# Second half of a two-layer gated model: routed tiles in place of dense experts, and row gathers spread over the whole batch

## The chip, the cores and the metric

The kernel runs on one core of a Trainium2 chip. The metric is the device time of one execution in microseconds. Everything is float32.

## The reference, cut to what matters

Eight batches of 512 tokens of width 256 go through two layers, each a gated cross attention to 1024 context rows and a gated feed-forward part. The first half of the kernel computes layer 0's attention and is not touched. The second half computes the rest:

```python
# layer 0, feed-forward: 4 heads pick 8 rows each from a table of 4096 hidden rows
s1, s2 = q1 @ sk1.T, q2 @ sk2.T                # 128 scores each, per head
# top 16 of each, the best 8 of the pair sums, softmax over them: probs, eidx
hg  = H_all[eidx]                              # 512 x 4 x 8 rows of 128
act = gelu(einsum('nhkf,nf->nhk', hg, x_proj)) * probs
x   = x + tanh(g) * (einsum('nhk,nhkf->nf', act, hg) @ Wv / 4)
# layer 1, attention: relu in place of softmax
x = x + tanh(g) * relu((relu(qp @ kp.T) / 16 + mask) @ vp)
# layer 1, feed-forward: router picks 2 of 8 experts, one shared expert for all tokens
scores = x @ router                            # 512 x 8, top 2 kept, gates = sigmoid
mid, sw = (x * gate_e) @ w_in[e], (x * gate_e) @ w_sw[e]     # 256 -> 512
out = shared(x) + sum_e (silu(mid) * sw) @ w_out[e]          # 512 -> 256
```

An expert's weights are three matrices of 512 KB.

## The kernel before

The kernel is written engine by engine, with explicit semaphores. Each engine has one program order, and `wait_ge` holds everything behind it on that engine. The second half is `keys_and_layer1` (from line 984). It loops over the batches; batch b computes layer 1 of batch b and, beside it, the table picks and the feed-forward part of layer 0 ("keys") of batch b + 1.

A batch before the change goes as follows.

1. Statistics of x_next (`RowNorm.statistics`, L692 and L696), power on GpSimd (`power`, L701 and L704), `apply` (L710), then values, transposed x, queries and the key scores of the next batch (L1524, L1548, L1554).
2. Eight key tiles of attention: scores (L1614) into two banks, VectorE's relu and mask into `logits` (L1461), and the sums with the values into ps_o (L1571). Between them VectorE makes the lists of the best eight (`lists`, L1301 and L1305) and the choice of rows (`choose`, L1325 to L1364, in eight pieces).
3. x is updated (L1471), normed again, and the router's scores (L1559) give the two experts (`route`).
4. 36 blocks: the shared expert and all 8 experts over all 512 tokens, four blocks of 128 hidden columns each. A block is `expert_products` (L1586, two products into ps_a and two into ps_b), silu on ScalarE (L1261), the product on VectorE (`hid`, L1489), and `expert_sums` (L1571) into ps_o. For each expert VectorE multiplies x by that expert's gates (`gated`, L1431), which come through DRAM, so that tokens that did not choose it count zero. SP loads each expert's three matrices again in every batch, two experts ahead.
5. Beside the 36 blocks run the gathers: GpSimd's `gather` (L1172) issues 128 indirect transfers, each of 128 rows of 512 B, in 8 halves of 16, into two slots of `rows`. VectorE's `combine` works on one half in four quarters, one behind each block: the product with the projection (L1374), the reduction to dots (L1379), the weights and the product with them (L1384, L1386), the sum over rows (L1390). The gelu of the dots is ScalarE's (L1229). Then the sums are transposed (L1530), multiplied with the output matrix (L1535) and added to x_next (L1399).

GpSimd's order in a batch is: power, power, wait for the chosen rows, 128 gathers. A startup ahead of batch 0 prepares that batch's picks.

## Time and profile before

| | |
|---|---|
| three runs | 4515.47, 4520.4, 4520.73 us, median 4520.4 |
| the profiled execution | 4520.25 us, of which the span of its instructions is 4518.6 |
| TensorE, VectorE, GpSimd, ScalarE busy | 89%, 60%, 53%, 29% of the span |
| granted TensorE clock, mean | 0.951 of full |
| first half, second half | to about 2094 us, and from there |
| DMA | 284.67 MB; the three expert matrices are 3 x 64 transfers of 512 KB |

Times are microseconds from the span's start. An idle time in brackets is that of the engine just before the instruction, with what ended it. One float32 matmul shows as two records, and the end of a matmul is modelled, so the distance of two starts says more than a duration. L numbers are lines of the kernel.

### The profile page before, as it was taken

To read this page: it belongs to the slowest core of one execution; us is meant where nothing else is said; L and a number is where in the kernel's file an instruction comes from. 1 tells how busy PE (TensorE), PEld (TensorE's weight loads), DVE (VectorE), ACT (ScalarE), POOL (GpSimd) and SP (SyncE) were. 2 spreads that over 40 slices of the span, in tenths; PEclk is the share of its full clock that TensorE was granted. 3 is DMA by queue.
4 is the path that set the end of the run, shared out by engine and by line. 5 is a ranking of instruction groups with operands and counts; after the bars stand their busy time and mean duration, and the time that the engine had idled before them with its cause. 6 is when DMAs were issued, how large, how long until landed. Compare 5 with 4: busy or idle time off the path is not lost.

```text
span 4518.6 us, 42649 instructions
## 1 busy us (share of the span) xinstructions
PE 4002.2 (89%) x13088; PEld 1903.8 (42%) x13088; DVE 2693.9 (60%) x3975; ACT 1305.3 (29%) x1744; POOL 2401.0 (53%) x1628
## 2 busy tenths in 40 slices
PE   7999999999999999976049999999999999999999
PEld 2232323223232323233025555555555555555555
DVE  4848576675858485655555565655656556565521
ACT  3434343443434343422012222222222222222211
POOL 5647474756656574722727637275372754727400
PEclk9999999999999999988579999999999999999999
DMA  2010110101010100024226526246262562627411
GB/s 95 19 34 19 29 25 17 40 15 38 14 38 19 38 19 19 19 79 133 44 62 84 113 66 123 76 87 118 60 125 78 100 115 62 110 79 101 103 40 68
DMA packets 148049, 284.67 MB, mean 63 GB/s; under 512 B 28256, under 2 KB 68640, under 8 KB 145504
## 3 DMA queue, kind: packets, MB, share of 16 engines
q0 software_dynamic: 35072, 79.76, 14.6%
q1 hardware_dynamic: 112656, 202.79, 14.4%
q8 instruction: 81, 1.33, 0.1%
q14 instruction: 96, 0.79, 0.1%
q10 hardware_dynamic: 144, 0.00, 0.0%
HBM read 231.98 MB, written 16.91 MB: 55 GB/s over the span
## 4 chain that ended last, share of the span: by engine, by line
POOL 19%; PE 16%; issue 8%; DVE 7%; DMA 2%; ACT 1%; DVEq 0%; SPq 0%; POOLq 0%; ACTq 0%
POOL s_rows L1172 19%; PE s_ps_o L1571 5%; PE s_ps_a L1586 4%; PE s_ps_b L1586 3%; DMA s_rows<-hidden_table,s_expert_at 2%; PE s_ps_m L1554 1%; PE s_ps_m L1524 1%; DVE s_acc L1390 1%; DVE s_best_at L1305 1%; PE s_ps_a L1614 1%; PE s_ps_m L1548 1%; DVE s_best L1301 1%; DVE s_top_at L1334 0%; DVE s_logits L1461 0%; DVE s_norm_normed L710 0%
## 5 line engine op out<-in xcount | busy, mean ns | idle before, releaser
L1172 POOL DMA_INDIRECT s_rows<-hidden_table,s_expert_at x1024 | 1174.9, 1147 | 366.6 <-issue 338.7
L496 DVE TENSOR_SCALAR s_probs<-ps_scores 128x1024 f32<-128x1024 f32 x512 | 619.2, 1213 | 446.3 <-PE ps_scores L615 401.5
L375 ACT ACTIVATE s_probs<-s_probs 128x1024 f32<-128x1024 f32 x512 | 541.3, 1057 | 908.5 <-DVE s_probs L496 907.4
L1571 PE MATMUL s_ps_o<-s_w_out,s_logits 128*128 128x256 f32 x2304 | 574.6, 395 | 91.2 <-DVE s_logits L1489 91.2
L615 PE MATMUL ps_scores<-s_query,s_krope 64*128 64x512 f32 x2048 | 582.0, 647 | 24.2 <-DVE s_probs L496 13.6
L1571 PEld LDWEIGHTS s_ps_o<-s_w_out,s_logits 128*128 128x128 f32 x2304 | 451.9, 198 | 288.2 <-DVE s_logits L1489 136.5
L629 PE MATMUL ps_av<-s_probs,s_v 128*64 128x512 f32 x2048 | 551.2, 619 | 0.5 <-ACT s_probs L375 0.5
L280 POOL TENSOR_TENSOR s_pool_prob_sum<-s_pool_prob_sum,s_probs 128x1024 f32<-128x1024 f32 x192 | 452.8, 2358 | 83.4 <-ACT s_probs L375 69.6
L1586 PE MATMUL s_ps_a<-s_xg,s_w_in 128*128 128x512 f32 x1024 | 488.9, 601 | 0.0
L1586 PE MATMUL s_ps_b<-s_xg,s_w_sw 128*128 128x512 f32 x1024 | 481.4, 593 | 0.0
L1261 ACT ACTIVATE s_logits<-s_ps_a 128x512 f32<-128x512 f32 x288 | 172.1, 598 | 868.3 <-PE s_ps_b L1586 867.6
L1489 DVE TENSOR_TENSOR s_logits<-s_logits,s_ps_b 128x512 f32<-128x512 f32 x288 | 196.9, 684 | 363.0 <-ACT s_logits L1261 362.9
L701 POOL TENSOR_TENSOR s_norm_rstd<-s_norm_meanvar,epsilon 128x4 f32<-128x4 f32 x24 | 4.7, 197 | 761.9 <-DVE s_norm_meanvar L696 761.9
L1374 DVE TENSOR_TENSOR s_prod<-s_rows,s_proj 128x2048 f32<-128x2048 f32 x64 | 146.8, 2294 | 408.3 <-DMA s_rows<-hidden_table,s_expert_at 408.0
L259 POOL TENSOR_TENSOR s_krope<-s_kraw,s_cosT 128x1024 f32<-128x1024 f32 x64 | 156.7, 2448 | 433.5 <-ACT s_kraw L354 433.5
L615 PEld LDWEIGHTS ps_scores<-s_query,s_krope 64*128 64x128 f32 x2048 | 157.0, 187 | 443.4 <-issue 304.9
L1586 PEld LDWEIGHTS s_ps_b<-s_xg,s_w_sw 128*128 128x128 f32 x1024 | 195.2, 191 | 244.9 <-issue 244.9
L478 DVE RECIPROCAL s_recip<-s_recip 128x128 f32<-128x128 f32 x256 | 237.8, 937 | 76.2 <-ACT s_recip L352 76.2
L629 PEld LDWEIGHTS ps_av<-s_probs,s_v 128*64 128x64 f32 x2048 | 108.6, 136 | 365.8 <-issue 289.0
L1586 PEld LDWEIGHTS s_ps_a<-s_xg,s_w_in 128*128 128x128 f32 x1024 | 198.0, 196 | 139.3 <-issue 126.0
L564 PE MATMUL ps_misc<-s_wkv,s_ctxT 128*128 128x512 f32 x512 | 241.0, 609 | 0.7 <-ACT s_v L347 0.7
L574 PE MATMUL ps_misc<-s_ctxT,s_wkv 128*128 128x512 f32 x512 | 238.1, 609 | 2.1 <-ACT s_latT L343 1.2
(167 smaller groups left out, 4772.3 us busy)
## 6 DMA issues: line engine op xcount, KB each, us to landing
s_kswap<-s_kraw SPq DMA_DIRECT2D x256, 128.0 KB, 2.3
s_w_in<-in_w_in SPq DMA_DIRECT2D x64, 512.0 KB, 5.1
s_w_sw<-in_w_sw SPq DMA_DIRECT2D x64, 512.0 KB, 6.4
s_w_out<-in_w_out SPq DMA_DIRECT2D x64, 512.0 KB, 8.1
s_rows<-hidden_table,s_expert_at POOLq DMA_INDIRECT x1024
s_gates_all<-gates_by_expert SPq DMA_DIRECT2D x64, 256.0 KB, 7.0
s_context<-in_ctx POOLq DMA_DIRECT2D x8, 1024.0 KB, 5.3
s_ctxT<-in_ctxT SPq DMA_DIRECT2D x8, 1024.0 KB, 4.8
```

What stands on the lines that cost most here:

```text
L280: nc.gpsimd.tensor_tensor(pool_sum[:], pool_sum[:], p, ALU.add).then_inc(pool_added, 1)
L375: nc.scalar.activation(p, p, ACT.Exp, scale=SCALE).then_inc(exp_done, 1)
L478: ins = nc.vector.reciprocal(recip[:, c], recip[:, c])
L496: nc.vector.tensor_scalar(probs[:, i % PROB_SLOTS, :], ps_s[i % SCORE_SLOTS][:], CLIP / SCALE, -CLIP / SCALE, ALU.min, ALU.max).then_inc(c ...
L564: ins = nc.tensor.matmul(out[:], ctxT[:, c, kt * P:(kt + 1) * P], wkv[:, c, INNER + h * HALF:INNER + (h + 1) * HALF], start=c == 0, stop=c ...
L574: ins = nc.tensor.matmul(out[:], wkv[:, c, t * P:(t + 1) * P], ctxT[:, c, h * HALF:(h + 1) * HALF], start=c == 0, stop=c == DC - 1)
L615: ins = nc.tensor.matmul(ps_s[i % SCORE_SLOTS][:, a * SEQ:(a + 1) * SEQ], krope[head, t % K_SLOTS, kt * P:(kt + 1) * P], query[head, t % 2 ...
L629: ins = nc.tensor.matmul(ps_av[t % 2][DHEAD * a:DHEAD * (a + 1), :], v[:, kt, col:col + DHEAD], probs[:, i % PROB_SLOTS, a * SEQ:(a + 1) * ...
L1172: nc.gpsimd.indirect_dma_start(out=rows[:, u % 2, k, :], out_offset=None, in_=d["table"], in_offset=bass.IndirectOffsetOnAxis(ap=expert_at ...
L1489: nc.vector.tensor_tensor(hid[:, n % 2, :], act_in[:, n % 2, :], ps_b[n % 2][:], ALU.mult).then_inc(h_ready, 1)
L1571: ins = nc.tensor.matmul(ps_o[:, j, :], lhsT(j), rhs, start=n == 0 and j % 2 == 0, stop=n == last, skip_group_check=True)
L1586: ins = nc.tensor.matmul(out[:], w[:, slot, c, f * P:(f + 1) * P], src[:, c, :], start=c == 0, stop=c == DC - 1)
```

## The change

It is confined to the second half.

- **Routed tiles.** The 32 blocks of the 8 experts over all tokens are replaced. VectorE counts the tokens of each expert (with a small matmul, `rank`) and computes for each token's two choices a slot; each expert's slots begin at a multiple of 128, which needs at most 15 tiles. ScalarE multiplies the normed rows by their gates, GpSimd scatters them with 8 indirect transfers of 1 KB rows to `slots_dram`, SP loads tile after tile of 128 slots back. TensorE transposes a tile's rows, multiplies them with the expert's matrices (512 columns wide, the expert's number in a register), transposes the hidden products and multiplies them with w_out. ScalarE evicts each step. The results go to `results_dram`; GpSimd gathers them back by the same places in the next batch, and VectorE adds them at its third key tile (`add_results`). The shared expert stays as it was in four blocks. It has one bank ps_a in place of two, and one buffer for silu's output.
- **Weights.** All eight experts' matrices are loaded once and stay in SBUF. The mask is no longer resident: it is loaded in eight pieces per batch into two slots.
- **Gathers.** 16 units of 8 transfers in three slots of `rows`, in place of 8 halves of 16 in two. GpSimd's order in a batch becomes: units 0 and 1, power, results back, units 2 to 4, power, units 5 and 6, scatter, units 7 to 15. VectorE's work on a unit is `dot` and `weigh`, at the points in `UNIT_AT`; the sum over rows is now three additions. Lists and the first half of the choice are made a batch further ahead, from PSUM without a copy, at the points in `LISTS_AT` and `CHOICE_AT`; the second half of the choice stands at the end of a batch and at the start of the next.
- The values and keys of the next batch's context are made a stage earlier.

```diff
-BLOCKS = (MOE + 1) * FT
...
+TILES = 2 * SEQ // P + MOE - 1
+STEPS = FT + TILES
+LOGIT_SLOTS = 3
...
+UNIT_AT = {0: ("start", "start"), 1: ("normed", "normed"), 2: (("kt", 3), ("kt", 4)), 3: ("attended", "updated"),
+           4: ("summed", "normed2"), 5: ("routed", ("shared", 0)), 6: (("shared", 1), ("shared", 2)),
+           7: (("tile", 1), ("tile", 2)), 8: (("tile", 3), ("tile", 4)), 9: (("tile", 5), ("tile", 6)),
+           10: (("tile", 7), ("tile", 8)), 11: (("tile", 8), ("tile", 9)), 12: (("tile", 10), ("tile", 11)),
+           13: (("tile", 12), ("tile", 13)), 14: (("tile", 14), "end"), 15: ("end", "end")}
+CHOICE_AT = {("tile", 4): (0, 1, 2), ("tile", 6): (3, 4, 5), ("tile", 7): (6,), ("tile", 9): (7,)}
+LISTS_AT = {("shared", 2): (0, 0), ("shared", 3): (0, 1), ("tile", 0): (1, 0), ("tile", 2): (1, 1),
+            ("tile", 10): (2, 0), ("tile", 11): (2, 1), ("tile", 12): (3, 0), ("tile", 13): (3, 1)}
+QUERIES_AT = {("tile", 6): 2, ("tile", 8): 3}
...
+        rows = sb("rows", [P, ROW_SLOTS, TOP, D_HIDDEN])
...
+        act_in, hid = logits[:, 2, :], logits[:, 0:2, :]
...
+        w_in, w_sw = sb("w_in", [P, MOE, DC, FF]), sb("w_sw", [P, MOE, DC, FF])
+        w_out = sb("w_out", [P, MOE, FT, DIM])
...
-            def expert_weights(b, e, first):
...
-                s = e % 2
-                sp.dma_start(w_in[:, s], d["w_in"][e].rearrange("(c p) n -> p c n", p=P)).then_inc(expert_in[s], 16)
-                sp.dma_start(w_sw[:, s], d["w_sw"][e].rearrange("(c p) n -> p c n", p=P)).then_inc(expert_in[s], 16)
-                sp.dma_start(w_out[:, s], d["w_out"][e].rearrange("(f p) n -> p f n", p=P)).then_inc(expert_in[s], 16)
...
+                stop_until(sp, scattered, 16 * 2 * XT * (b + 1))
...
+                def tile_in(i):
+
+                    if i >= 2:
+                        stop_until(sp, xsT_made, TILES * b + i - 1)
+                    sp.dma_start(xs[:, i % 2, :], d["slots_dram"][i * P:(i + 1) * P, :]).then_inc(xs_in[i % 2], 16)
...
-            gather(0, True)
-            with pool.Fori(0, BATCH - 1) as b:
-                for n in range(2):
-                    norm.power(pool, 2 * b + n)
-                pool.wait_ge(experts, choices(b + 1, None) + 1)
-                gather(b + 1)
...
+            def gather(kb, u, first=False):
+                slot, (prior, batches) = ROW_SLOT[u], unit_before(u)
+                pool.wait_ge(experts, choices(kb, 2 * u // UNITS2, u // KEY_HEADS if first else None) + 1)
+                if not (first and batches):
+                    stop_until(pool, used, UNITS2 * (kb - batches) + prior + 1)
+                for k in range(TOP):
+                    at = u * TOP + k
+                    nc.gpsimd.indirect_dma_start(
+                        out=rows[:, slot, k, :], out_offset=None, in_=d["table"],
+                        in_offset=bass.IndirectOffsetOnAxis(ap=expert_at[:, at:at + 1], axis=0),
...
+            def scatter(b):
+                pool.wait_ge(placed, b + 1)
...
+                for k, src in ((0, gated_rows), (1, norm.out)):
+                    stop_until(pool, rows_gated, 2 * b + k + 1)
+                    for j in range(XT):
+                        at = k * XT + j
                         nc.gpsimd.indirect_dma_start(
+                            out=d["slots_dram"],
+                            out_offset=bass.IndirectOffsetOnAxis(ap=place_at[:, at:at + 1], axis=0),
+                            in_=src[:, j, :], in_offset=None,
...
+            def batch(b, keys, first=False):
+                if keys:
+                    for u in range(2):
+                        gather(b + 1, u)
+                norm.power(pool, 2 * b)
+                if not first:
+                    results_back(b - 1)
+                if keys:
+                    for u in range(2, 5):
+                        gather(b + 1, u)
+                norm.power(pool, 2 * b + 1)
+                if keys:
+                    for u in range(5, 7):
+                        gather(b + 1, u)
+                scatter(b)
+                if keys:
+                    for u in range(7, UNITS2):
+                        gather(b + 1, u)
...
+                def silu(n):
+                    act.wait_ge(a_ready, STEPS * b + n + 1)
+                    if not (first and n == 0):
+                        act.wait_ge(h_ready, STEPS * b + n)
+                    nc.scalar.activation(act_in, ps_a[0][:], ACT.Silu).then_inc(a_out, 1)
...
+            def dot(kb, u):
+                slot, done = ROW_SLOT[u], (UNITS2 * kb + u) * WEIGH
+                mine = slot_units(slot)
+                dve.wait_ge(gathered[slot], 16 * TOP * (len(mine) * kb + mine.index(u) + 1))
+                if u % KEY_HEADS == 0:
+                    j = u // KEY_HEADS
+                    dve.wait_ge(proj_loaded[j % 2], 16 * (2 * kb + j // 2 + 1))
+                nc.vector.tensor_tensor(prod[:].rearrange("p (k f) -> p k f", f=D_HIDDEN), rows[:, slot],
+                                        proj[:, u // KEY_HEADS % 2, :].unsqueeze(1).to_broadcast([P, TOP, D_HIDDEN]),
+                                        ALU.mult).then_inc(weighed, 1)
+                dve.wait_ge(weighed, done + 1)
+                nc.vector.tensor_reduce(dots[:, u % 2, :], prod[:].rearrange("p (k f) -> p k f", f=D_HIDDEN), AX.X,
+                                        ALU.add).then_inc(dotted, 1)
...
+            def weigh(o, b, kb, u):
+                n, r, done = u % 2, rows[:, ROW_SLOT[u]], (UNITS2 * kb + u) * WEIGH
+                dve.wait_ge(gelued, UNITS2 * kb + u + 1)
+                nc.vector.tensor_tensor(dots[:, n, :], acts[:, n, :], prob[:, u, :], ALU.mult).then_inc(weighed, 1)
+                dve.wait_ge(weighed, done + 2)
+                nc.vector.tensor_tensor(r, r, dots[:, n, :].unsqueeze(2).to_broadcast([P, TOP, D_HIDDEN]),
+                                        ALU.mult).then_inc(weighed, 1)
+                dve.wait_ge(weighed, done + 3)
+                nc.vector.tensor_tensor(r[:, 0:4], r[:, 0:4], r[:, 4:8], ALU.add).then_inc(weighed, 1)
+                dve.wait_ge(weighed, done + 4)
+                nc.vector.tensor_tensor(r[:, 0:2], r[:, 0:2], r[:, 2:4], ALU.add).then_inc(weighed, 1)
+                if u % KEY_HEADS == 0 and u:
+                    wait_made(dve, o, b, ("accT", u // KEY_HEADS - 1))
+                dve.wait_ge(weighed, done + 5)
+                nc.vector.tensor_tensor(acc[:, u % KEY_HEADS, :], r[:, 0, :], r[:, 1, :], ALU.add).then_inc(used, 1)
...
+            def tile_products(b, i, e):
+                n = FT + i
+                pe.wait_ge(xsT_out, TILES * b + i + 1)
+                pe.wait_ge(a_out, b * STEPS + n)
+                pe.wait_ge(h_ready, b * STEPS + n - 1)
+                for w, out, done in ((w_in, ps_a[0], a_ready), (w_sw, ps_b[n % 2], b_ready)):
+                    for c in range(DC):
+                        ins = nc.tensor.matmul(out[:], xsT[:, i % 2, c, :],
+                                               w[:, bass.ds(e, 1), c, :].rearrange("p a f -> p (a f)"),
+                                               start=c == 0, stop=c == DC - 1)
+                    ins.then_inc(done, 1)
...
+            def tile_hidden(b, i):
+                n = FT + i
+                pe.wait_ge(h_ready, b * STEPS + n + 1)
+                if i >= 1:
+                    pe.wait_ge(hT_out, TILES * b + i)
+                for f in range(FT):
+                    ins = nc.tensor.transpose(ps_h[:, f, :], hid[:, n % 2, f * P:(f + 1) * P], ident[:])
+                ins.then_inc(hT_made, 1)
+                pe.wait_ge(hT_made, TILES * b + i + 1)
...
+            def tile_outs(b, i, e):
+                pe.wait_ge(hT_out, TILES * b + i + 1)
+                if i >= 1:
+                    pe.wait_ge(y_out, TILES * b + i)
+                for f in range(FT):
+                    ins = nc.tensor.matmul(ps_y, hT[:, i % 2, f, :],
+                                           w_out[:, bass.ds(e, 1), f, :].rearrange("p a n -> p (a n)"),
+                                           start=f == 0, stop=f == FT - 1)
+                ins.then_inc(y_ready, 1)
...
+                for s in range(TILES + 2):
+                    if s < TILES:
+                        tile_products(b, s, expert[s])
+                    if s + 1 < TILES:
+                        tile_rows(b, s + 1)
+                    if 1 <= s <= TILES:
+                        tile_hidden(b, s - 1)
+                    if s >= 2:
+                        tile_outs(b, s - 2, expert[s - 2])
+                    if s < TILES:
```

## Rows read from the trace of the kernel before

**Rows 1.** The page, part 1: busy us, share of the span, instructions.

```profile
PE 4002.2 (89%) x13088; PEld 1903.8 (42%) x13088; DVE 2693.9 (60%) x3975; ACT 1305.3 (29%) x1744; POOL 2401.0 (53%) x1628
```

**Rows 2.** Instructions of line L692 on x_next: ns min/median/max, first and last start.

```profile
L692 DVE BATCH_NORM_STATS2 s_norm_sums<-s_x_next x32: 407/410/429, 2319.7 to 4269.4; 128x6 f32<-128x256 f32 x32
```

**Rows 3.** Windows: us; busy PE, PEld, DVE, ACT, POOL; clock, DMA share, GB/s.

```profile
2880.00:3161.00 281.00, 259.56 (x805) 154.42 (x804) 165.70 (x300) 65.03 (x95) 150.61 (x132) 0.96 0.50 93
4270.00:4518.00 248.00, 231.61 (x736) 139.69 (x734) 51.31 (x95) 31.58 (x51) 2.44 (x4) 0.97 0.16 56
```

**Rows 4.** Waits from 2603 to 4269: us in total, times, longest.

```profile
POOL s_norm_rstd L701 <- DVE s_norm_meanvar L696: 507.2, 12, 55.2
DVE s_prod L1374 <- DMA s_rows<-hidden_table,s_expert_at: 299.9, 43, 11.5
...
PE s_ps_o L1571 <- DVE s_logits L1489: 78.4, 32, 6.0
```

**Rows 5.** Instructions on s_rows in one batch: ns min/median/max, first and last start.

```profile
L1172 POOL DMA_INDIRECT s_rows<-hidden_table,s_expert_at x128: 951/955/2986, 2941.0 to 3132.0; - x128
```

**Rows 6.** Timeline of TensorE in one batch: start, duration, instruction, idle before.

```profile
2920.44 1.89 PE L1571 MATMUL s_ps_o<-s_vp,s_logits 128*128 128x256 f32 x8
2922.16 1.88 PE L1614 MATMUL s_ps_a<-s_qp,s_kp 128*128 128x512 f32 x4
2923.88 1.89 PE L1571 MATMUL s_ps_o<-s_vp,s_logits 128*128 128x256 f32 x8
...
2944.44 3.23 PE L1559 MATMUL s_ps_m<-s_router,s_xT 128*128 128x8 f32 x16 [0.77 <-ACT s_xT L1210]
...
2958.23 0.60 PE L1564 MATMUL s_ps_m<-ident,s_gates 128*8 128x128 f32 x4
...
3041.98 3.78 PE L1571 MATMUL s_ps_o<-s_w_out,s_logits 128*128 128x256 f32 x8 [5.53 <-DVE s_logits L1489]
3045.56 2.70 PE L1586 MATMUL s_ps_a<-s_xg,s_w_in 128*128 128x512 f32 x4
3048.09 1.88 PE L1586 MATMUL s_ps_b<-s_xg,s_w_sw 128*128 128x512 f32 x4
```

**Rows 7.** Timeline of GpSimd in the same batch.

```profile
2973.98 0.95 POOL L1172 DMA_INDIRECT s_rows<-hidden_table,s_expert_at  x1 [0.30 <-issue]
2975.24 2.75 POOL L1172 DMA_INDIRECT s_rows<-hidden_table,s_expert_at  x1 [0.30 <-issue]
...
3009.36 0.95 POOL L1172 DMA_INDIRECT s_rows<-hidden_table,s_expert_at  x1 [0.30 <-issue]
```

**Rows 8.** Timeline of VectorE: end of the startup, then the same batch.

```profile
2319.09 0.48 DVE L1399 SCALAR_TENSOR_TENSOR s_x_next<-s_ps_m,s_gate,s_x_next 128x256 f32<-128x256 f32 x1 [3.02 <-PE s_ps_m L1535]
...
2947.71 0.19 DVE L1411 COPY s_router_scores<-s_ps_m 128x32 f32<-128x32 f32 x1 [5.26 <-PE s_ps_m L1559]
...
2969.59 2.28 DVE L1379 TENSOR_REDUCE s_dots<-s_prod 128x16 f32<-128x2048 f32 x1
...
2974.66 0.17 DVE L1384 TENSOR_TENSOR s_dots<-s_acts,s_prob 128x16 f32<-128x16 f32 x1
2974.87 2.29 DVE L1386 TENSOR_TENSOR s_rows<-s_rows,s_dots 128x2048 f32<-128x2048 f32 x1
...
2979.02 3.66 DVE L1390 TENSOR_REDUCE s_acc<-s_rows 128x128 f32<-128x2048 f32 x1
2982.59 1.22 DVE L1431 TENSOR_TENSOR s_xg<-s_xT,s_gates_all 128x1024 f32<-128x1024 f32 x1
...
3012.60 2.29 DVE L1374 TENSOR_TENSOR s_prod<-s_rows,s_proj 128x2048 f32<-128x2048 f32 x1 [7.56 <-DMA s_rows<-hidden_table,s_expert_at]
```

**Rows 9.** Timeline of ScalarE around one gelu in that batch.

```profile
2968.08 1.28 ACT L1229 ACT_TABLE_LOAD   x1
2971.90 0.22 ACT L1229 ACTIVATE s_acts<-s_dots 128x16 f32<-128x16 f32 x1 [2.54 <-DVE s_dots L1379]
2972.14 1.28 ACT L1261 ACT_TABLE_LOAD   x1
```

1020 lines of the change are left out of this document (656 added, 364 removed).

## The prediction

> **What bounds the kernel now.** I read the page's engine shares first, then the second half batch by batch, then the waits inside it, then single rows. Over the whole span TensorE is 89% busy and GpSimd 53% [rows 1]. The change touches the second half only. There the first statistics of x_next fall at 2319.7 us and the last at 4269.4 [rows 2]; the last are the fourth of a batch's four, about 1 us after the first, so seven batches take 4268.4 - 2319.7 = 1948.7 us, 278.4 each, and the eighth, which has no picks to prepare, takes 4518.6 - 4268.4 = 250.2. In a batch of 281 us TensorE is busy 259.6, VectorE 165.7, GpSimd 150.6, ScalarE 65.0 [rows 3]. TensorE waits for little: 78.4 us in six batches for VectorE's hidden products [rows 4], and VectorE is late there because it stands in order behind a wait for gathered rows (299.9 us in six batches) [rows 4]. GpSimd meanwhile waits 507.2 us in twelve pieces for VectorE's statistics [rows 4]: its 128 gathers run from 2941.0 to 3132.0 [rows 5], only while the dense experts run. So TensorE's work is the bound, with some 13 us a batch of gather delay on top, and GpSimd stands still for 85 us of every batch.
>
> **What leaves TensorE.** Two 128x512 products (four records) take 1.72 us from start to start, and so do four 128x256 sums (eight records) [rows 6]. A dense block is two such groups of products and one of sums, 5.16 us, and 36 blocks are 185.8 us a batch. After it there are 4 shared blocks, 20.6 us, and 15 tiles. A tile has four 128x512 products (3.44), four 128x256 sums (1.72), and six transposes; four take 0.60 with the tail, so about 0.11 each [rows 6], 0.7 in all. With 0.25 for the new wait on its own transposes I take 6.1 us, 91.5 a batch. TensorE falls by 74 us a batch, and by nothing where another engine takes over. The weight's address now comes from a register, of which no row here has a price: between 0 and 0.3 us on each of 12 matmuls of a tile (a matmul of this kind runs 0.43 from start to start, and the sequencer works ahead); I take 0 with 1.5 us a batch for the fifteen register loads, and leave the rest to the range.
>
> **What GpSimd gets.** A gather is 0.95 us and 0.30 of issue, 1.26 from start to start [rows 7]. The change adds 8 scatters and 8 gathers of results: 144 x 1.26 = 181 us. These have rows of 1 KB, not 512 B; bounds 1.26 to 2.5 us each, I take 1.26, as the row is the time of writing 128 descriptors whatever their length. To this come stalls: the gather at 2975.24 takes 2.75, 1.79 too much, and under it lies VectorE's 2.29 us product of s_rows and s_dots with both inputs in SBUF; the 3.66 us reduction at 2979.02 stretches none [rows 7, 8]. The 1.22 us products on s_xg cost about 0.4. This fits 191 us for 127 steps against 160 unstretched [rows 5]. Now each of 16 units has 0.17 + 1.21 + 0.69 + 0.37 + 0.22 us of such work in one chain (about 2.2 lost) and a 1.21 us product alone (0.6 lost): 2.8 x 16 = 45 us, against 26 before. With 5 for choices, routing and the sums of results, and 2.6 for the two powers, GpSimd needs 234 us a batch. It is the new bound.
>
> The page "SBUF — State Buffer" of the Trainium skill, section "SBUF: two separate sides", says more: the loser of the shared port pair is blocked for the whole instruction. By that rule all 3.87 us of a unit's two-input work would be lost, 62 us a batch and not 45; the rows say 1.79 of 2.29, so I go by the rows, and the rule's result is a rival below.
>
> **What lies around it, step by step.** E is the end of the last gather of a batch's units (u 15), T0 the start of the tile loop, both on one clock. One unit's gathers are 12.9 us (8 x 1.26 + 2.8). A unit on VectorE is 1.25 + 1.25, then 0.2 + 1.25 + 0.7 + 0.4 + 0.25 = 2.8, and 0.3 for the gelu: halves of [rows 8], since a unit has 1024 elements and not 2048.
> - E to E+12: landing 2.3 (the gather at 3009.36 ends at 3010.31, the product starts at 3012.60 [rows 7, 8]), unit 15 with 5.6, then 3.0 for transpose, copy and keys matmul, and 0.5 for the sum [rows 8]. The next batch begins.
> - E+12 to E+27: statistics 2, pieces 2 to 5 of the second choice 7, unit 0 6. GpSimd has two units and then the power: E+27 as well. The power now stands behind gathers 0 and 1, and a choice and a unit hide that; without them VectorE would stand 13 us.
> - E+27 to E+41: norm 1.6, transposes, copies, queries, first scores; unit 1's gelu stands behind the query evictions on ScalarE, and the first logits behind unit 1.
> - E+41 to E+72: eight key tiles of 3.44 [rows 6], and 3 for unit 2 and for the mask, which is now loaded in pieces behind ctxT. The added results (2.7 us) hide here.
> - E+72 to E+84: relu, x, statistics, power, norm. GpSimd is out of gathers at about E+76 and waits 3 us.
> - E+84 to E+120: transposes 1.1, copies 1.3, router 3.2 [rows 6], then some 20 dependent small operations of 0.19 [rows 8] with 0.15 between: places known at about E+100. GpSimd does gathers 5 and 6 until E+105, then eight scatters until E+115; landing and the first tile's load, 2.3 each, E+120.
> - The shared expert runs beside this from E+101: 20.6, 3.4 for the first silu behind a gelu and its table load (1.28, [rows 9]), 3 for a clock at its lower level (the sums after an idle stretch of 5.53 us take 3.78 for 1.89 [rows 6]). With 1.5 for the shared sum and 1.5 for the register loads T0 = E+131.
> - Tile loop: the last unit shares its slot with unit 13, which is weighed at tile 13. So gather 15 starts at T0 + 88 and ends at T0 + 101. VectorE has 76 us of work in 91, ScalarE 4.7 of 6.1 in a tile with a gelu (two table loads of 1.28 and 0.22 [rows 9]); both fit.
>
> That gives 232 us, and GpSimd by itself gives 234. Two nearly equal chains that wait for each other cost something; with 4 to 6 for other idle stretches at the lower clock I take **238 us a batch**.
>
> **Ends.** Startup: 16 units of 12.9 are 206 us, the same as the 128 gathers now; VectorE also gets the next batch's lists, but has time (even in a later batch it waits 7.56 us for rows ahead of one half [rows 8]). Lists read PSUM directly, and against that 12.6 MB of weights come in at once. I take -4, bounds -10 to +15. Last batch, from the pieces above without units: 61.5 to the ranks, 4 for the places, 10 scatters, 5 landing, T0 at 86, tiles 93 and tail 4, store and results 16, sum and output 7: 206 us, against 250.2.
>
> **Sum**, against the profiled run's own 4520.25 us (span 4518.6 and 1.65 around it; the median of the runs is 4520.4): 4520.25 - 7 x 40.4 - 44 - 4 = **4189 us**, about 7% less. Removing the weight loads of every batch gives nothing by itself: no row shows TensorE waiting for a weight.
>
> **Rivals.**
> - *The gathers don't run on.* GpSimd's queue is in order: both powers, the results and the scatter stand in it, and every dot stands in VectorE's order ahead of hidden products. If each side waits for the other at the scatter, at the power and at unit 15, the stalls add up instead of hiding: 234 + 12 to 16 + 12 = 258 to 262 a batch, 4189 + 7 x 22 = 4343 us. For it: 7 to 13 us waits for rows already put 78.4 us of idle on TensorE [rows 4]. Against: three slots, and dots placed later than the rows.
> - *The whole lock is lost.* 17 us more a batch on GpSimd, 251 plus 1 to 2 of waiting: 4189 + 7 x 14 = 4287 us. The section of the Trainium skill named above gives this. Against it: 1.79 of 2.29 in the row.
> - *GpSimd is held less.* If a chain of short products costs no more than s_xg's do now (0.4 to 0.6), it needs 215, and the chain of steps without idle losses 224: 4189 - 7 x 14 - 10 = 4080 us.
> - *Slower than now: the tile ladder.* A tile goes TensorE, ScalarE, VectorE, TensorE, ScalarE, TensorE, with one buffer for silu's input. If TensorE stops at every turn, it falls to its lower level as in [rows 6] (2.70 and 3.78 for 1.88), and 6.1 becomes some 12 us: +88 a batch, about 4189 + 8 x 83 = 4850 us. It decides from 9 us a tile on, where a batch passes 281. Against: blocks of 5.16 run now without such gaps, in two-deep order, and the granted clock is 0.96 [rows 3]. "TensorE: Matmul & The Clock Gate" of the Trainium skill, section "HAM oscillation — how this bites in real kernels", describes such a loop, slowed by re-throttling at every step; the row after 5.53 us idle agrees that a pause is followed by the lower level.
>
> **Chances.** Forecast 0.50 (own range 4120 to 4250), gathers that don't run on 0.20, whole lock 0.10, held less 0.12, ladder 0.08. The range 4080 to 4400 takes in the first four but for their edges. About 0.2% is what a measurement can tell from no change. Faster 0.91, within 0.02, slower 0.07.
>
> **What would show it.** A batch of 232 to 244 between first statistics; GpSimd with gathers in nearly all of it, 144 indirect transfers of 1.26 at least and stretched ones under two-input products; waits of VectorE for rows spread over the batch; TensorE some 188 us busy of 238; a tile of about 6 us where nothing is awaited. Wrong would be: tiles of 9 us or more, GpSimd idle for over 15 us a batch, scatters of 2 us each, gaps between matmuls of a tile put down to issue, or a startup longer than 225 us.

## The result and the profile after

The changed kernel takes 4275.6 us (median of four runs, 4271.9 to 4286.8) against 4520.6 for the kernel before on the same chip: a ratio of 0.946, 95% interval 0.9447 to 0.9476. It is faster, by 5.4%. The forecast was 4189 us with a range of 4080 to 4400, so the sign and the range hold and the likeliest time was 87 us too low; the narrower range given to the forecast's own case, 4120 to 4250, is missed. The profiled execution has a span of 4272.8 us.

The page of the changed kernel, part 1 (busy us, share of the span, instructions) and its group of the row gathers (busy us, mean ns, idle before):

```profile
PE 3496.0 (82%) x11808; PEld 1622.7 (38%) x11808; DVE 2593.4 (61%) x4568; ACT 1439.7 (34%) x2118; POOL 2428.3 (57%) x1758
...
L1305 POOL DMA_INDIRECT s_rows<-hidden_table,s_expert_at x1024 | 1053.9, 1029 | 625.4 <-issue 363.1
```

The first statistics of x_next in it:

```profile
L692 DVE BATCH_NORM_STATS2 s_norm_sums<-s_x_next x32: 408/409/429, 2318.6 to 4057.6; 128x6 f32<-128x256 f32 x32
```

TensorE has 506 us less work ([rows 1] has 4002.2). The last row answers to [rows 2]. Of its 32 starts the last is the fourth of a batch's four; the last batch itself starts at 4056.6. Seven batches now take 4056.6 - 2318.6 = 1738.0 us, 248.3 each, where they took 278.4; the forecast was 238. The last batch takes 216.2 (206 forecast, 250.2 before). The miss is 7 x 10.3 + 10 + 3 for the startup, some 85 us.

Windows of the changed kernel (columns as in [rows 3]): one batch, 100 us of its tile loop, and the last batch.

```profile
2813.00:3066.00 253.00, 194.14 (x644) 118.81 (x644) 153.34 (x374) 81.71 (x142) 154.20 (x148) 0.88 0.42 77
...
2940.00:3040.00 100.00, 92.36 (x324) 54.06 (x325) 65.58 (x167) 48.64 (x83) 47.16 (x45) 0.98 0.35 65
...
4056.00:4272.00 216.00, 160.83 (x540) 98.09 (x540) 37.69 (x89) 42.02 (x82) 25.71 (x28) 0.86 0.15 45
```

The tile ladder does not stall TensorE: it is busy 92.36 of 100 us at a granted clock of 0.98. Over the whole batch it has 194 of 253 us at 0.88; no engine fills the batch. Waits of the changed kernel, 2560 to 3809 us, five batches (us in total, times, longest), which answer to [rows 4]:

```profile
POOL s_rows L1305 <- DVE s_acc L1667: 206.2, 25, 17.2
...
PE s_ps_m L1923 <- DVE s_norm_normed L710: 109.6, 10, 20.6
...
POOL s_norm_rstd L701 <- DVE s_norm_meanvar L696: 65.7, 5, 15.7
DVE s_logits L1811 <- DMA s_mask_or_rows<-in_maskT: 65.2, 14, 8.2
...
DVE s_best L1565 <- PE s_ps_m L1909: 58.8, 35, 5.7
...
DVE s_norm_sums L692 <- issue: 15.8, 4, 4.5
...
DVE s_prod L1644 <- DMA s_rows<-hidden_table,s_expert_at: 14.7, 5, 3.1
```

GpSimd stands (206.2 + 65.7) / 5 = 54 us a batch waiting for VectorE. VectorE's wait for gathered rows, 299.9 us in six batches before, is 14.7 in five. So the forecast's sentence "It is the new bound" about GpSimd is wrong, and one of its signs of being wrong has come, "GpSimd idle for over 15 us a batch". The gathers are ahead of their use in all but the last unit of a batch. That unit waits for a slot that VectorE frees, and VectorE then waits for its rows (GpSimd, then VectorE, at the end of the batch that starts at 2813):

```profile
3039.15 0.94 POOL L1305 DMA_INDIRECT s_rows<-hidden_table,s_expert_at  x1 [15.26 <-DVE s_acc L1667]
```

```profile
3052.70 1.22 DVE L1644 TENSOR_TENSOR s_prod<-s_rows,s_proj 128x1024 f32<-128x1024 f32 x1 [2.90 <-DMA s_rows<-hidden_table,s_expert_at]
```

What remains is the turn of VectorE, TensorE and ScalarE through a batch, and three other waits show in it: for the mask's pieces (13 us a batch), of VectorE in a top list for TensorE's score job (12 us), and up to 4.5 us of "issue" ahead of a batch. (A score job is a piece of a later batch's key scores, from which VectorE makes the top lists. A hidden product is VectorE's product behind silu, one for each shared block and each tile.) A fourth is on TensorE, ahead of the tile loop of one batch (timeline: start, duration, instruction, idle before):

```profile
2930.04 3.67 PE L1963 MATMUL s_ps_o<-s_w_out_shared,s_logits 128*128 128x256 f32 x8 [3.21 <-DVE s_logits L1766]
2933.55 1.02 PE L1909 MATMUL s_ps_m<-s_subkeys,s_qn 128*128 128x512 f32 x2
2934.41 0.59 PE L1920 MATMUL s_ps_m<-s_wkeys,s_accT 128*128 128x256 f32 x2
2940.56 3.53 PE L1989 MATMUL s_ps_a<-s_w_in,s_ctxT_or_tiles 128*128 x4 [5.55 <-issue]
2943.92 1.88 PE L1989 MATMUL s_ps_b<-s_w_sw,s_ctxT_or_tiles 128*128 x4
```

3.21 us waiting for a hidden product, then 5.55 in which nothing that the profile shows is awaited, and the products after it at the lower clock (3.53 for 1.88).

### The profile page after: what moved, and what is told of

It reads as the page before. It is cut to its first block and busy times, and to the rows that moved or that the text cites. A ratio compares the mean times of both kernels' runs of the same rounds, so it can differ in the third digit from the quotient of the medians.

```text
span 4272.8 us, 44057 instructions
## 1 busy us (share of the span) xinstructions
PE 3496.0 (82%) x11808; PEld 1622.7 (38%) x11808; DVE 2593.4 (61%) x4568; ACT 1439.7 (34%) x2118; POOL 2428.3 (57%) x1758
## 5 line engine op out<-in xcount | busy, mean ns | idle before, releaser
L1305 POOL DMA_INDIRECT s_rows<-hidden_table,s_expert_at x1024 | 1053.9, 1029 | 625.4 <-issue 363.1
L615 PE MATMUL ps_scores<-s_query,s_krope 64*128 64x512 f32 x2048 | 582.0, 646 | 23.9 <-DVE s_probs L496 14.6
L1989 PE MATMUL s_ps_a<-s_w_in,s_ctxT_or_tiles 128*128 x480 | 243.0, 631 | 64.5 <-issue 39.2
L2020 PE MATMUL s_ps_o<-s_w_out,s_ctxT_or_tiles 128*128 x960 | 235.8, 388 | 49.2 <-PE s_ps_o L2010 41.7
L564 PE MATMUL ps_misc<-s_wkv,s_ctxT 128*128 128x512 f32 x512 | 241.0, 608 | 0.7 <-ACT s_v L347 0.7
L1989 PE MATMUL s_ps_b<-s_w_sw,s_ctxT_or_tiles 128*128 x480 | 231.3, 605 | 0.0
L263 POOL TENSOR_TENSOR s_kswap<-s_kswap,s_sinT 128x1024 f32<-128x1024 f32 x64 | 150.6, 2354 | 124.5 <-DMA s_kswap<-s_kraw 124.5
L469 DVE TENSOR_TENSOR s_prob_sum<-s_prob_sum,s_probs 128x1024 f32<-128x1024 f32 x128 | 217.4, 1698 | 0.3
L276 POOL TENSOR_TENSOR s_pool_prob_sum<-s_probs 128x1024 f32<-128x1024 f32 x64 | 160.1, 2501 | 99.9 <-DVE s_prob_sum L469 97.3
L2020 PEld LDWEIGHTS s_ps_o<-s_w_out,s_ctxT_or_tiles 128*128 128x128 f32 x960 | 172.5, 189 | 94.1 <-issue 75.5
L266 POOL TENSOR_TENSOR s_krope<-s_krope,s_kswap 128x1024 f32<-128x1024 f32 x64 | 187.7, 2933 | 5.0
L1644 DVE TENSOR_TENSOR s_prod<-s_rows,s_proj 128x1024 f32<-128x1024 f32 x128 | 156.2, 1220 | 53.4 <-DMA s_rows<-hidden_table,s_expert_at 49.3
```

The costliest lines, as they stand in the source:

```text
L469: nc.vector.tensor_tensor(psum[:], pool_sum[:] if first else psum[:], probs[:, i % PROB_SLOTS, :], ALU.add).then_inc(added, 1)
L564: ins = nc.tensor.matmul(out[:], ctxT[:, c, kt * P:(kt + 1) * P], wkv[:, c, INNER + h * HALF:INNER + (h + 1) * HALF], start=c == 0, stop=c ...
L615: ins = nc.tensor.matmul(ps_s[i % SCORE_SLOTS][:, a * SEQ:(a + 1) * SEQ], krope[head, t % K_SLOTS, kt * P:(kt + 1) * P], query[head, t % 2 ...
L1305: nc.gpsimd.indirect_dma_start(out=rows[:, slot, k, :], out_offset=None, in_=d["table"], in_offset=bass.IndirectOffsetOnAxis(ap=expert_at[ ...
L1989: ins = nc.tensor.matmul(out[:], xsT[:, i % 2, c, :], w[:, bass.ds(e, 1), c, :].rearrange("p a f -> p (a f)"), start=c == 0, stop=c == DC - 1)
L2020: ins = nc.tensor.matmul(ps_y, hT[:, i % 2, f, :], w_out[:, bass.ds(e, 1), f, :].rearrange("p a n -> p (a n)"), start=f == 0, stop=f == FT ...
```

## The experiments

My theory after the trace: a batch is bound by the in-order chain of VectorE, TensorE and ScalarE (called the chain theory below). The rival is the forecast's own: GpSimd bounds it, and a shorter chain only moves waits. Twelve kernels were run. "Us" is the ratio to the kernel before times 4520.6, since the chips differ by up to 0.4%; only ratios are compared.

| kernel | ratio to before | 95% interval | us |
|---|---|---|---|
| changed kernel | 0.9461 | 0.9447 to 0.9476 | 4277 |
| e1_half_gather | 0.9295 (one run) | - | 4202 |
| e2_mask_last | 0.9337 | 0.9321 to 0.9352 | 4221 |
| e3_lag_lists | 0.9458 | 0.9442 to 0.9474 | 4276 |
| e4_unrolled | 0.9434 | 0.9418 to 0.9450 | 4265 |
| e5_loads_spread | 0.9407 | 0.9392 to 0.9423 | 4253 |
| e6_no_drain | 0.9410 | 0.9394 to 0.9426 | 4254 |
| e7_mask_unrolled | 0.9321 | 0.9305 to 0.9336 | 4214 |
| e8_norm_first | 0.9373 | 0.9356 to 0.9390 | 4237 |
| e9_lag_and_spread | 0.9300 | 0.9282 to 0.9318 | 4204 |
| e10_four_edits | 0.9144 | 0.9127 to 0.9160 | 4134 |
| e11_lists_later | 0.9118 | 0.9102 to 0.9135 | 4122 |
| e12_units_earlier | 0.9010 | 0.8995 to 0.9025 | 4073 |

The same stages were read in each trace, as differences of start times on VectorE's timeline, means of the second to the sixth batch. The marks are: first statistics (start), first and last logits, places (s_place_at), fourth hidden product, shared sum (s_x_now<-s_ps_o), first and last tile's hidden product, next start. Here are the marks of the batch at 2813 in the changed kernel, so that the reading can be followed:

```profile
2813.22 1.40 DVE L692 BATCH_NORM_STATS2 s_norm_sums<-s_x_next 128x6 f32<-128x256 f32 x4 [4.52 <-issue]
2840.45 1.45 DVE L1811 SCALAR_TENSOR_TENSOR s_logits<-s_ps_a,s_mask_or_rows 128x512 f32<-128x512 f32 x2
...
2870.60 0.69 DVE L1811 SCALAR_TENSOR_TENSOR s_logits<-s_ps_a,s_mask_or_rows 128x512 f32<-128x512 f32 x1 [8.23 <-DMA s_mask_or_rows<-in_maskT]
2901.39 0.17 DVE L1732 TENSOR_SCALAR s_place_at<-s_place_f 128x8 uint32<-128x8 f32 x1
2929.30 0.69 DVE L1766 TENSOR_TENSOR s_logits<-s_logits,s_ps_b 128x512 f32<-128x512 f32 x1 [0.33 <-DVE s_best_at L1569]
2938.01 1.27 DVE L1839 SCALAR_TENSOR_TENSOR s_x_now<-s_ps_o,gate,s_x_now 128x1024 f32<-128x1024 f32 x1
2945.91 0.69 DVE L1766 TENSOR_TENSOR s_logits<-s_logits,s_ps_b 128x512 f32<-128x512 f32 x1 [6.62 <-issue]
3042.13 0.69 DVE L1766 TENSOR_TENSOR s_logits<-s_logits,s_ps_b 128x512 f32<-128x512 f32 x1 [1.17 <-PE s_ps_b L1989]
3066.09 1.41 DVE L692 BATCH_NORM_STATS2 s_norm_sums<-s_x_next 128x6 f32<-128x256 f32 x4 [3.47 <-issue]
```

| kernel | start to logits | logits | to places | to 4th hidden | to shared sum | to tile 0 | tile loop | tail | batch |
|---|---|---|---|---|---|---|---|---|---|
| changed | 28.0 | 28.8 | 29.8 | 27.2 | 9.0 | 8.4 | 96.2 | 23.7 | 251.2 |
| e1 | 28.2 | 21.8 | 30.1 | 27.6 | 8.5 | 8.5 | 96.2 | 20.4 | 241.4 |
| e2 | 27.7 | 22.1 | 29.1 | 27.2 | 8.7 | 8.9 | 96.2 | 23.8 | 243.8 |
| e3 | 27.6 | 29.5 | 29.7 | 26.0 | 4.6 | 15.2 | 96.2 | 23.9 | 252.8 |
| e4 | 27.8 | 32.4 | 30.3 | 26.1 | 8.2 | 9.6 | 95.6 | 20.7 | 250.7 |
| e5 | 27.9 | 30.0 | 29.2 | 27.6 | 8.9 | 7.9 | 96.2 | 24.2 | 251.9 |
| e6 | 28.1 | 29.3 | 29.4 | 27.6 | 8.7 | 9.0 | 94.4 | 25.4 | 251.7 |
| e7 | 27.5 | 22.1 | 31.0 | 26.4 | 8.5 | 9.0 | 95.7 | 20.8 | 241.0 |
| e8 | 22.1 | 24.6 | 36.3 | 26.9 | 9.0 | 8.6 | 96.2 | 23.4 | 247.1 |
| e9 | 28.0 | 29.5 | 29.1 | 26.0 | 4.6 | 5.4 | 96.2 | 23.8 | 242.6 |
| e10 | 27.9 | 22.0 | 29.3 | 25.7 | 4.6 | 5.4 | 93.4 | 24.8 | 233.1 |
| e11 | 27.9 | 21.9 | 29.7 | 26.4 | 4.6 | 5.4 | 91.1 | 25.1 | 232.2 |
| e12 | 27.9 | 22.2 | 28.9 | 25.7 | 4.6 | 5.4 | 96.0 | 14.7 | 225.4 |

**e1_half_gather: is GpSimd the bound?**

```diff
-                for k in range(TOP):
+                for k in range(TOP if first else TOP // 2):
```

The count that the dot product waits for is changed to match. The kernel leaves out half of the picks' rows: the other four of a unit keep old values, so its results are not the reference's.

> Leaves out half of the picks' rows from batch 1 on: a unit has 4 gathers in place of 8 (the other four rows keep old values), all else is as in the changed kernel. It asks whether GpSimd is the bound. If GpSimd is the bound, as the prediction said: 64 gathers of 1.29 us less a batch, 83 us, so that other steps take over at once; in all at least 30 us a batch less, seven batches 200 us or more, about 4060 us. If the bound is the in-order chain of VectorE, TensorE and ScalarE (I hold this now): only the gathers after unit 13 at the end of a batch (8 of 1.3 become 4, twice where unit 14's are late too) and the power behind gathers 0 and 1 move, 5 to 12 us a batch, so 4190 to 4240 us.

4209.7 us, a ratio of 0.9295. A batch is 241.4 us against 251.2, with 64 gathers of some 83 us taken off it: 9.8 us, not 83. GpSimd's waits only grew (window 2560 to 3809):

```profile
POOL s_rows L1305 <- DVE s_acc L1670: 463.2, 41, 32.1
```

The chain theory stands and the rival falls. One part was not expected: 7.0 of the 9.8 us are in the logits stage, where the waits for the mask vanish (0.2 us in five batches). SyncE issued the mask's last pieces no earlier: 36.4 us from the start of the batch at 2813, 37.5 in the third batch here. But from its first to its last logits four gathers start here, and 17 in the changed kernel. So the lateness has two sources, what SyncE issues ahead of the pieces and the gathers' traffic beside them (e2 takes away the first). The tail gives 3.3 more. This kernel has one run; its tile loop, which the edit should leave alone, is the 96.2 us of the others.

**e2_mask_last: what are the mask's waits worth?**

```diff
-                    if kt == 4:
+                    if kt == KT - 1:
```

> SyncE issues the store of the previous batch's output and the 1 MB load of the next context behind the last piece of the mask, no longer behind piece 4. It asks what the mask waits in the attention stage are worth (VectorE waits 65.2 us for mask pieces in five batches of the changed kernel, 13 us a batch, 8.23 and 5.54 us in the two largest of one batch). Chain theory: 6 to 10 us a batch come off, 45 to 80 us in all, 4195 to 4230 us, unless the context's load then comes too late for the keys of the context (a few us given back). If GpSimd is the bound: VectorE only waits longer elsewhere, 4265 to 4280 us.

Ratio 0.9337, 56 us less than the changed kernel (12.4 thousandths of 4520.6). The logits stage is 22.1 us, 6.7 less, and the rest of the batch is in the mean what it was. VectorE's waits in the same window:

```profile
DVE s_logits L1811 <- DMA s_mask_or_rows<-in_maskT: 11.5, 3, 4.1
```

The edit has a cost, which the whole gain already contains: the 1 MB load of the context is now later, and TensorE waits for it, 14.2 us in these five batches, where the changed kernel has no such wait. The stage up to the places did not grow in the mean (29.1 against 29.8), but it is longest, 30.8, in the batch with the longest such wait, 4.7 us. Every later kernel with this edit has that wait (11.1 us in five batches in e12, 20.0 in e8). Of the 13 us a batch that the wait list showed, half were worth time; the others lay beside TensorE's own work.

**e3_lag_lists: VectorE standing in the lists.**

```diff
+                    if p == ("shared", 3) and lists_too:
+                        lists(o, b, b + 2, ("s", 0, 0))
...
                                                ALU.mult, ALU.add).then_inc(shared_added, 1)
+                if lists_too:
+                    lists(o, b, b + 2, ("s", 0, 1))
```

> VectorE takes the top lists of the two score jobs of the shared stage one point later: the first after the fourth hidden product, the second after the shared sum. It asks what it costs that VectorE stands in them (4.15 and 4.74 us in one batch) while TensorE waits for the hidden product behind them. Chain theory: the shared stage of 37.5 us shortens by 4 to 8 us, in six batches that have lists, 24 to 50 us in all, 4225 to 4250 us. If GpSimd is the bound: 4270 to 4280 us. If the clock at its lower level is what stretches the stage: under 2 us a batch, over 4262 us.

Ratio 0.9458: nothing. My expectation was wrong. The time is the one that I had expected if GpSimd were the bound (4270 to 4280 us); e1 speaks against that, and the trace says what happened. The waits for the score job fell from 58.8 to 12.7 us, the shared sum came 1.2 + 4.4 = 5.6 us earlier, and the first tile's product came no earlier: its stretch grew from 8.4 to 15.2. TensorE in that stretch:

```profile
2933.54 1.99 PE L1968 MATMUL s_ps_o<-s_w_out_shared,s_logits 128*128 128x256 f32 x8 [1.68 <-DVE s_logits L1766]
2935.37 1.02 PE L1914 MATMUL s_ps_m<-s_subkeys,s_qn 128*128 128x512 f32 x2
2936.23 0.59 PE L1925 MATMUL s_ps_m<-s_wkeys,s_accT 128*128 128x256 f32 x2
2945.88 3.78 PE L1994 MATMUL s_ps_a<-s_w_in,s_ctxT_or_tiles 128*128 x4 [9.06 <-issue]
```

9.06 us of "issue", where the code has fifteen reads of an expert's number into a register. In the changed kernel most of that time lay beside VectorE's lists, which held the shared sum back.

**e4_unrolled: the loop's edge.** Each `with eng.Fori(1, BATCH - 2) as b:` of the second half becomes `for b in range(1, BATCH - 2):` (GpSimd's to BATCH - 1).

> The hardware loop over batches of the second half is written out on all five engines; nothing else changes. It asks whether the 4.5 us without a named cause ahead of the first statistics of a batch are the loop's edge and stand on the path. If they are the edge and on the path: 4 to 5 us at each of 4 to 5 edges, 16 to 25 us less, 4250 to 4260 us. If instructions must be fetched anyway: the idle time stays, 4272 to 4280 us. If GpSimd is the bound: the idle time goes and the span doesn't, 4270 to 4280 us.

Ratio 0.9434, whose interval overlaps that of the changed kernel: some 12 us less, not clear of noise. The "issue" idle ahead of the statistics is gone from the wait list, so it was the loop's edge, and the tail is 3.0 us shorter; the logits stage is 3.6 longer, with 81.7 us of waits for the mask in place of 65.2. The edge was on the path, and the mask took its time over.

**e5_loads_spread: what do fifteen register loads cost?**

```diff
-                expert = [pe.value_load(expert_no[0:1, i:i + 1], min_val=0, max_val=MOE - 1) for i in range(TILES)]
+                expert = []
+                load_expert(0)
...
                         tile_products(b, s, expert[s])
+                    if s + 1 < TILES:
+                        load_expert(s + 1)
```

> TensorE reads the number of a tile's expert into a register right behind the products of the tile before it, no longer all fifteen ahead of the tile loop. It asks what the fifteen register loads cost: in the run that took lists later TensorE stood 9.06 us put down to issue between the last matmul of the shared stage and the first tile product, and the first products behind it took 3.78 and 3.17 us for 1.88 (lower clock). If the loads are the cause (0.6 us each, one at a time) and hide behind products when spread: the stretch from the fourth hidden product to the first tile's, 17.4 us, falls by 3 to 6 us in batches with lists and 8 to 10 us in the two without, 35 to 55 us in all, 4225 to 4245 us. If a load costs the same 0.6 us wherever it stands: the tile loop of 96.2 us grows by about 8 and nothing is won, 4270 to 4295 us. If the idle time has another cause (a wait for the shared sum): 4270 to 4285 us with an unchanged loop.

Ratio 0.9407, 24 us less, half of what I expected. In batches with lists the stretch is almost unchanged (8.9 + 7.9 for 9.0 + 8.4), since now the lists hold it. In the two without, it fell from 17.4 and 17.1 us to 8.8 and 8.0. First the changed kernel, then this one, TensorE ahead of the last batch's tiles:

```profile
4140.55 1.99 PE L1963 MATMUL s_ps_o<-s_w_out_shared,s_logits 128*128 128x256 f32 x8 [1.68 <-DVE s_logits L1766]
4150.74 3.78 PE L1989 MATMUL s_ps_a<-s_w_in,s_ctxT_or_tiles 128*128 x4 [8.19 <-issue]
4154.31 2.45 PE L1989 MATMUL s_ps_b<-s_w_sw,s_ctxT_or_tiles 128*128 x4
```

```profile
4135.67 1.99 PE L1963 MATMUL s_ps_o<-s_w_out_shared,s_logits 128*128 128x256 f32 x8 [1.68 <-DVE s_logits L1766]
4139.13 1.98 PE L1989 MATMUL s_ps_a<-s_w_in,s_ctxT_or_tiles 128*128 x4 [1.47 <-DVE s_x_now L1839]
4140.95 1.88 PE L1989 MATMUL s_ps_b<-s_w_sw,s_ctxT_or_tiles 128*128 x4
```

8.19 us become 1.47, and the 1.8 + 0.6 us that the lower clock took of the first products go as well (granted clock 0.68 from 4140 to 4156 in the changed kernel, 1.00 from 4135 to 4145 in this one). The tile loop did not grow (96.2): a load between products is hidden.

**e6_no_drain: TensorE's wait for its own transposes.**

```diff
                 ins.then_inc(hT_made, 1)
-                pe.wait_ge(hT_made, TILES * b + i + 1)
-                pe.sem_inc(h_used, 1)
```

VectorE waits on hT_made for a tile's hidden buffer, and h_used counts the shared sums alone.

> TensorE no longer waits for its own four transposes of the hidden tile before it signals that the hidden buffer is free; VectorE waits on the transposes' own counter. It asks whether the tile loop is bound by TensorE, at 6.87 us a tile with the other jobs in it (96.2 us from the first hidden product to the last), and what the 0.39 us wait (25.1 us in 65 tiles) is worth. If TensorE bounds the loop: 0.3 to 0.4 us a tile, 4 to 6 us a batch, 32 to 48 us in all, 4228 to 4245 us. If the turn through ScalarE and VectorE bounds it: the idle time moves to another wait, 4270 to 4280 us.

Ratio 0.9410, 23 us less, where I had expected 32 to 48. The loop of the last batch is 78.7 us against 86.8, 0.58 a tile and more than the wait that was taken out (25.1 us in 65 tiles of the changed kernel, 0.39 each); with the other jobs in it only 94.4 against 96.2. So TensorE bounds the loop where it has no lists, and VectorE shares in it where it has. Both theories had a part.

**e7_mask_unrolled: the edge again, with the mask out of the way.** The edits of e2 and e4.

> The mask's pieces ahead of the store and the context's load, and the batch loop written out, together. Written out alone, the end of a batch was 3 to 4 us shorter in the trace and the attention stage as much longer, since the mask's last pieces came no earlier: the batches kept 248 us. It asks whether the loop's edge is worth its 4 us once the mask doesn't end the stage. If so: 237 to 239 us a batch, 15 to 22 us less than the 4228 us of the mask's order alone, 4205 to 4215 us. If the 3 to 4 us go into another wait again: 4222 to 4232 us.

Ratio 0.9321 against 0.9337 for the mask alone, intervals overlapping. In the traces a batch has 241.0 us against 243.8: 3.0 off the tail, 1.9 more up to the places. The 1.9 go with the context's late load. TensorE waits for it 1.9, 5.8, 0.6, 5.7 and 5.6 us in the second to the sixth batch, and in these the stage up to the places takes 29.4, 32.1, 30.1, 31.8 and 31.8. TensorE in the third:

```profile
2866.48 9.61 PE L1928 MATMUL s_ps_m<-s_ctxT_or_tiles,s_wk 128*128 128x512 f32 x16 [5.79 <-DMA s_ctxT_or_tiles<-in_ctxT]
```

So the edge is worth some 3 us at each of four or five places, and the late load takes part of it back; the times can't settle so little.

**e8_norm_first: an order that was worse.** With e2's edit, GpSimd takes `norm.power` behind unit 0's gathers and the results behind unit 1's, VectorE and ScalarE take the norm's work first, the results are added at key tile 5, and:

```diff
-UNIT_AT = {0: ("start", "start"), 1: ("normed", "normed"), 2: (("kt", 3), ("kt", 4)), 3: ("attended", "updated"),
+UNIT_AT = {0: ("start", "start"), 1: (("kt", 2), ("kt", 3)), 2: (("kt", 7), "attended"), 3: ("attended", "updated"),
```

> With the mask's order as before it: at the start of a batch the row norm comes first on all engines (GpSimd takes the power behind gather 0 and no longer behind 1; VectorE applies the norm ahead of the second choice and unit 0; ScalarE evicts transposes and queries ahead of the exponentials), unit 1 stands in key tiles 2 and 3, the results are added at key tile 5, unit 2 behind key tile 7. It asks what it costs that the start of attention stands behind a choice and two units (27.8 us from first statistics to first logits). Chain theory: 9 to 13 us of it go, 2 to 5 come back where unit 2 now stands at the end of attention, 4 to 10 us a batch net, 4160 to 4200 us. If GpSimd bounds that half of the batch (seven gathers of a unit, results and scatter before the tiles): the wait turns up ahead of the scatter or of unit 2, 4220 to 4240 us.

Ratio 0.9373, 16 us slower than e2. 5.6 us of the start went, as the chain theory had it, 2.5 came back in the logits and 7.2 up to the places. VectorE after the last logits:

```profile
2615.72 0.69 DVE L1812 SCALAR_TENSOR_TENSOR s_logits<-s_ps_a,s_mask_or_rows 128x512 f32<-128x512 f32 x1 [2.65 <-PE s_ps_a L2047]
2616.33 1.22 DVE L1645 TENSOR_TENSOR s_prod<-s_rows,s_proj 128x1024 f32<-128x1024 f32 x1
...
2625.84 1.41 DVE L692 BATCH_NORM_STATS2 s_norm_sums<-s_x_now 128x6 f32<-128x256 f32 x4
...
2632.78 1.23 DVE L1645 TENSOR_TENSOR s_prod<-s_rows,s_proj 128x1024 f32<-128x1024 f32 x1 [2.18 <-DMA s_rows<-hidden_table,s_expert_at]
```

The whole of unit 2 (5.7 us) stands ahead of the statistics, and unit 4's product, ahead of the norm, waits 2.18 us for rows. A unit taken from in front of one step stood in front of another, and a row that comes late is paid there. The time, 4237, is in the range that I had expected if GpSimd bounds this half of the batch (4220 to 4240), and part of that is so: VectorE's waits for rows are 26.9 us in five batches against 14.6 in e2, 2.5 a batch. The larger part is VectorE's own order, the 5.7 us of unit 2. No run takes the two apart.

**e9_lag_and_spread: two covers of one stretch.** The edits of e3 and e5.

> Both the later lists of the shared stage and the register loads spread over the tiles. Each alone left the stretch from the fourth hidden product to the first tile's at 16.8 to 19.8 us in batches with lists (17.4 before); the loads alone took 8.6 and 9.1 us off it in the two batches without lists. It asks whether lists on VectorE and loads on TensorE are two covers of one stretch. If so, together they take off what neither did: 17.4 falls to 9 to 12 us in every batch, 6 us or more in each of eight, 45 to 65 us against the changed kernel, a ratio to before of 0.932 to 0.936. If the stretch has a third cause (the first tile's rows arriving): the ratio is that of the loads alone, 0.940 to 0.942.

Ratio 0.9300: 73 us less, where the two alone gave 1 and 24, and more than the 45 to 65 that I had expected. From the fourth hidden product to tile 0 it is now 4.6 + 5.4 = 10.0 us against 17.4. Each had hidden the other.

**e10_four_edits: do they add?** The edits of e2, e3, e5 and e6.

> Four edits together: the mask's pieces first, the later lists, the spread loads, no wait for the own transposes. If the parts stand one behind the other in the batch's chain, their gains add: 12.4e-3 of the time before for the mask, 11 to 14e-3 for lists and loads, 5e-3 for the transposes: a ratio of 0.916 to 0.920, about 4150 us. If GpSimd takes over on the way (it needs 181 us and about 10 of stall a batch, and a batch would be some 230): its waits for VectorE's used rows go, gathers fill the whole batch, and the ratio stays over 0.925.

Ratio 0.9144. The three steps alone give 12.4 + 16.1 + 5.1 = 33.6 thousandths off 0.9461, 0.9125. That is just under the interval: they add but for some 9 us, at 233.1 us a batch, and it is a little under the 0.916 to 0.920 expected. GpSimd does not hold the batch back.

**e11_lists_later: lists in the tile loop.** In addition each score job's lists stand one tile after the job:

```diff
-            ("tile", 10): (2, 0), ("tile", 11): (2, 1), ("tile", 12): (3, 0), ("tile", 13): (3, 1)}
+            ("tile", 7): (2, 0), ("tile", 9): (2, 1), ("tile", 11): (3, 0), ("tile", 13): (3, 1)}
```

> The same four edits, and in the tile loop VectorE takes each score job's lists one tile after TensorE makes it; the last four score jobs stand two tiles apart (7, 9, 11, 13) and no longer in tiles 10 to 13. It asks why the tile loop without the transposes' wait is 94.4 us in batches with lists and 80.6 us without them (82.4 and 78.7), where TensorE has only 6.6 us more work in it. If VectorE stands in lists waiting for a score job while a hidden product is due: the loop falls by 3 to 7 us in six batches, 20 to 40 us less than with four edits. If VectorE's own work (units, lists and choices in 94 us) bounds it: under 10 us.

Ratio 0.9118, an interval that overlaps e10's; in the traces the loop is 2.3 us shorter and the tail 0.3 longer. Some 12 us less by the ratios, nearer to what the theory of VectorE's own work gives (under 10) than to the 20 to 40 of the other. What bounds the loop then was not tested further. The trace shows the next candidate, GpSimd ahead of the gathers of unit 15 (the second row):

```profile
2972.61 0.94 POOL L1305 DMA_INDIRECT s_rows<-hidden_table,s_expert_at  x1 [0.30 <-issue]
2985.52 0.95 POOL L1305 DMA_INDIRECT s_rows<-hidden_table,s_expert_at  x1 [11.96 <-DVE s_acc L1667]
```

**e12_units_earlier: the tail.** On top of e11:

```diff
-           7: (("tile", 1), ("tile", 2)), 8: (("tile", 3), ("tile", 4)), 9: (("tile", 5), ("tile", 6)),
-           10: (("tile", 7), ("tile", 8)), 11: (("tile", 8), ("tile", 9)), 12: (("tile", 10), ("tile", 11)),
-           13: (("tile", 12), ("tile", 13)), 14: (("tile", 14), "end"), 15: ("end", "end")}
+           7: (("tile", 0), ("tile", 1)), 8: (("tile", 2), ("tile", 3)), 9: (("tile", 3), ("tile", 4)),
+           10: (("tile", 5), ("tile", 6)), 11: (("tile", 7), ("tile", 8)), 12: (("tile", 8), ("tile", 9)),
+           13: (("tile", 10), ("tile", 11)), 14: (("tile", 12), ("tile", 13)), 15: (("tile", 14), "end")}
```

> The four edits and the later lists of the run before, and units 7 to 15 stand one or two tiles earlier (unit 13 is weighed at tile 11 and no longer at 13, so that gather 15 can run in the loop, and unit 15's dot product stands at tile 14). It asks whether the tail of a batch (25.1 us from the last tile's hidden product to the next batch) is gather 15 waiting for unit 13's slot, GpSimd having stood 27 us in the tile loop. If so: 8 to 12 us of the tail go in each of seven batches, less 1 to 3 us where rows now come later than the product that reads them, a ratio to before of 0.897 to 0.903, about 4070 us. If GpSimd, with 181 us of transfers and some 10 of stall in a batch of then 222, bounds the loop: VectorE's waits for rows come back, the tile loop grows, and the ratio is 0.906 to 0.912.

Ratio 0.9010, median 4074.4 us: 9.9% less than the kernel before and 4.8% less than the changed one. The tail fell from 25.1 to 14.7 us and the loop grew from 91.1 to 96.0. So 10 us of the tail were unit 15's gathers waiting for unit 13's slot. Part of what the loop gave back has a name:

```profile
2951.32 0.29 DVE L1667 TENSOR_TENSOR s_acc<-s_rows 128x128 f32<-128x128 f32 x1 [4.36 <-PE s_ps_m L1921]
```

Unit 12 now ends at tile 9, and its last sum waits for a transpose of s_acc that TensorE makes at tile 10. Moving that job a tile forward was not tried.

## Why the forecast was right in sign and 87 us too low

**TensorE's work leaves and is not replaced: right.** 194 us busy in a batch against 259.6 [rows 3]; the forecast had 188. The change as a whole gave 30 us a batch. No run has the routed tiles without the spread gathers, or these without those, so what each gave stays open.

**The gathers run on: right.** They start in nearly every part of a batch but the end of the tile loop, and VectorE's wait for rows is 3 us a batch against 50 [rows 4]. The rival of gathers that don't run on falls, and so does the ladder, by the 92.36 busy us of 100 at clock 0.98. The scatters cost nearly what the forecast took: eight of them take 10.96 us from the first start to the next gather's (2903.05 to 2914.01), 1.37 each at 1 KB a row; the forecast had 1.26.

**The step that failed is the stall: "2.8 x 16 = 45 us", "about 2.2 lost" in the chain of short products.** The mean gather is 1029 ns (the page, above) and the median 947: 128 x (1.029 - 0.947) = 10.5 us a batch, 0.66 a unit and not 2.8. The part for a dot's product alone was right: 83 gathers start under one (there are 128 products) and are 0.55 us longer in the mean, for 0.6. The part for the chain was not: 75 gathers start under a scaling of the rows and are 0.35 longer in the mean, for 2.2 a unit, and the three sums behind it hold none. The row of all gathers (ns min/median/max, first and last start):

```profile
L1305 POOL DMA_INDIRECT s_rows<-hidden_table,s_expert_at x1024: 938/947/1991, 2114.7 to 4042.9; - x171
```

And two gathers on GpSimd's timeline, with the second half of a unit on VectorE's under them:

```profile
2919.29 0.94 POOL L1305 DMA_INDIRECT s_rows<-hidden_table,s_expert_at  x1 [0.30 <-issue]
2920.54 1.38 POOL L1305 DMA_INDIRECT s_rows<-hidden_table,s_expert_at  x1 [0.30 <-issue]
```

```profile
2919.88 1.23 DVE L1658 TENSOR_TENSOR s_rows<-s_rows,s_dots 128x1024 f32<-128x1024 f32 x1
2921.14 0.69 DVE L1661 TENSOR_TENSOR s_rows<-s_rows 128x512 f32<-128x512 f32 x1
2921.86 0.42 DVE L1663 TENSOR_TENSOR s_rows<-s_rows 128x256 f32<-128x256 f32 x1
2922.32 0.29 DVE L1667 TENSOR_TENSOR s_acc<-s_rows 128x128 f32<-128x128 f32 x1
```

Under 2.63 us of two-input work two gathers stand, and one is 0.43 longer. It starts under the scaling and ends 0.81 us after the scaling's end; the first sum, 0.69 us long, runs beside it and costs it nothing more.

The traces give one rule for both kernels. A gather that starts under a two-input product of 1.2 or 2.3 us is held until that product ends. In the changed kernel 164 gathers start so; 135 are longer, and all of these end 0.81 to 0.90 us behind the end of their product, and the other 29 start in its last 0.22 us. In the kernel before 162 of 171 are longer and end 0.80 to 0.84 us behind it. The stretched gather of [rows 7] is one: its product ends at 2974.87 + 2.29 = 2977.16, it ends at 2977.99. A gather that already runs when the product starts is not held (138 in the changed kernel, none longer), and neither is any of the 69 that start under the sums of 0.42 and 0.29 us. So a chain can hold a gather once, by its first product, and not with all its length. This is read from the traces, and no kernel was built to test it. I had read 1.79 of 2.29 as a share of all two-input time, and it was what was left of one product when the gather started.

The rule of the Trainium skill ("SBUF — State Buffer", section "SBUF: two separate sides") is that the loser is blocked for the whole instruction. The trace agrees in that a held gather waits for the product's end. It does not show the other direction: VectorE's products take 1.22 to 1.28 us whether a gather runs or not. What the forecast made of the rule, all 3.87 us of a unit, gave 62 us a batch, and the runs show 10.5.

GpSimd's own work in the window of 253 us is the 154.20 us of its 148 instructions and 0.30 of issue at each, 199 us, for the 234 forecast; with 54 us of standing the window is full.

**So the rival "held less" had the right mechanism, and the wrong time,** since the chain of steps around it, 224 to 232 in the forecast, is really 251. And the rival nearest in time, the whole lock with 4287 us, had GpSimd as the bound even more than the forecast did. Term by term for the batch that starts at 2813.2, where E is 2796.4 (the previous batch's last gather, with its 0.95):

| mark | forecast | measured | what was missing |
|---|---|---|---|
| batch start | E+12 | E+16.8 | the loop's edge, 4.5 (e4, e7) |
| first logits | E+41 | E+44 | nothing more |
| last scores used | E+72 | E+78 | mask 5.54 and 8.23 us late (e2: 6.7 a batch); against it, the first two scores stand ready and only the later ones come 3.4 apart |
| places | E+100 | E+105 | nothing more |
| tile loop starts | E+131 | E+144 | register loads 9, lists 9, each under the other (e3, e5, e9) |
| gather 15 ends | E+232 | E+254 | tile 6.87 with jobs, 6.2 without, against 6.1; slot of unit 13 freed T0+98, not +88 (e12) |

The forecast gave the registers "1.5 us a batch for the fifteen register loads", with the sequencer working ahead. They take 8.2 to 9.1 us with the array idle, about 0.6 each, and another 2.4 for the lower clock behind that idle time (e5). It gave the mask and unit 2 together 3 us. It left the score and key jobs on TensorE out of the tile: the loop is 96.2 us with all of them and 86.8 in the last batch, which has none. And nowhere did it count that VectorE stands in a list behind a score job. These errors all made the chain too short; that of the stall made GpSimd too long; so a wrong bound came out 10 us a batch from the truth. That it came so near is luck: a forecast with the stall right but the chain as it stood (4080) would have been further off.

**The clock.** The granted clock of the changed kernel's batch is 0.88 where it was 0.96 [rows 3]. In the tile loop it is 0.98, ahead of the loop (2813 to 2940) 0.82 and behind it (3040 to 3066) 0.75: the rest of the batch, with its idle stretches, is at the lower of the two levels part of the time. In a batch of e12, with less idle time, it is 0.93. An edit that takes out idle time wins clock with it, and the run times don't tell the two apart; in e5 alone the rows do, 6.7 us of idle time and 2.4 of clock. "TensorE: Matmul & The Clock Gate" of the Trainium skill, section "HAM oscillation — how this bites in real kernels", describes pauses that bring the lower level; the rows at 4150.74 and 4139.13 (e5) agree with it, and its oscillation inside the ladder was not seen.

## What to carry to other kernels

When the dense bound goes, look through the batch in order, not at engine totals: every wait that it used to hide (a mask behind a large store, a list behind a score job, a run of register loads, a loop's edge) now stands in the path. A load that is moved out of one's way can be the next to come late, as the context's did behind the mask. Two stalls of about equal length beside each other show as next to nothing when either is removed alone (1 and 24 us, together 73; most of the 24 came from the two batches where only one of them exists), so an edit that gives nothing is reason to look at what became late next. And an in-order engine that owns a ring of buffers is paced by where the consumer frees them: weighing unit 13 two tiles earlier, with the units around it, was worth 49 us, nearly as much as the waits for the mask.

## What the runs showed of the hardware

- Fifteen reads of a small integer from SBUF into TensorE's registers, one after the other: 8.19 and 9.06 us with the array idle. Spread, one behind each tile's products: no change of the tile loop (96.2 us both).
- The edge of the batch loop: 3.5 to 4.5 us of idle on VectorE ahead of the first instruction, gone when the loop is written out (e4). The longer program costs no time that the runs show.
- Indirect transfers of 128 rows take GpSimd the same 0.95 to 1.0 us and 0.30 of issue with 512 B rows, with 1 KB rows, and in the direction of DRAM (0.97), where nothing stretches them.
- A gather (0.95 us) that starts under a two-input VectorE product of 1.2 or 2.3 us ends 0.80 to 0.90 us behind the product's end: 297 gathers in the two kernels, longer by up to 1.04 us in the changed one. One that already runs when the product starts, or that starts under a sum of 0.42 or 0.29 us, is not longer, and the product is not longer either (1.22 to 1.28 us).
